# Attention and fp4 feed-forward on eight cores: weight tiles quantized one head pair ahead of their transposes, causal masks on VectorE instead of GpSimd, accumulators copied whole to SBUF

**Trace summary.** The page is one execution under the profiler, slowest core; times in us unless marked ns, Lnnn a source line. Parts: engine busy times, 40 slices in busy tenths (PEclk is TensorE's granted clock), DMA queues, the critical chain, the costliest instruction groups (busy, mean ns, idle before and its releaser), DMA issues.

```text
span 9162.9 us, 57077 instructions; the slowest of 8 cores (9126.1 to 9162.9 us)
## 1 busy us (share of the span) xinstructions
PE 3727.6 (41%) x12440; PEld 1301.4 (14%) x12440; DVE 4420.9 (48%) x7419; ACT 1591.8 (17%) x1818; POOL 735.6 (8%) x373
## 2 busy tenths in 40 slices
PE   2223223223323333433334325566355555545545
PEld 0000001001011111101101101112112212212112
DVE  5553453453443443244443542200587586685784
ACT  0101111112112122212221223355000000000000
POOL 0011011001001001100000001011000100101001
PEclk9655555555556556655655556777676877777777
DMA  1000000000000000000000000000200200100101
GB/s 61 15 26 25 22 19 24 16 24 22 18 20 23 13 20 21 19 15 19 23 24 19 19 28 12 10 9 9 69 19 17 71 23 25 59 30 29 57 21 39
DMA packets 209720, 236.15 MB, mean 26 GB/s; under 512 B 109672, under 2 KB 158952, under 8 KB 208232
## 3 DMA queue, kind: packets, MB, share of 16 engines
q1 hardware_dynamic: 88992, 164.78, 5.7%
q10 hardware_dynamic: 120400, 67.71, 2.3%
HBM read 164.76 MB, written 67.70 MB: 25 GB/s over the span
## 4 chain that ended last, share of the span: by engine, by line
DVE 47%; PE 20%; issue 10%; ACT 9%; DMA 6%; POOL 5%; DVEq 2%; ACTq 1%; SPq 1%; POOLq 0%
DVE f_qs_c L46 13%; PE ps_o L46 13%; DVE qs_c L46 12%; ACT expb L46 6%; POOL expb L46 4%; PE ps_a L46 4%; PE ps_b L46 3%; DVE f_qs_m L46 3%; DVE qs_m L46 2%; DMA dtsw<-dsw_d 2%; DVE t0f L46 2%; DVEq L45 2%; DVE bn L46 1%; DMA dsw_d<-dtmp 1%; DVE hq L46 1%
## 5 line engine op out<-in xcount | busy, mean ns | idle before, releaser
L46 PE MATMUL ps_o<-expb,VhX 128*128 128x512 bf16 x2304 | 871.1, 467 | 631.3 <-POOL expb L46 381.5
L46 DVE COPY dtmp<-ps_o 64x512 f32<-64x512 f32 x128 | 88.1, 688 | 2041.3 <-PE ps_o L46 1987.1
L46 POOL TENSOR_TENSOR expb<-expb,masks 128x1024 bf16<-128x1024 bf16 x256 | 541.4, 2115 | 5855.6 <-ACT expb L46 5841.3
L46 ACT ACTIVATE expb<-ps_a 128x1024 bf16<-128x1024 f32 x576 | 590.4, 1025 | 1954.4 <-PE ps_a L46 1831.9
L46 PE MATMUL ps_o<-identb,wcast 128*128 128x128 bf16 x664 | 164.6, 265 | 1869.8 <-DVE wcast L46 1734.7
L46 PE MATMUL ps_a<-wgb,xqT_S 128*128 128x512 bf16 (+1 forms) x1536 | 772.5, 503 | 123.5 <-DMA wub<-wquT_s 78.7
L46 PE MATMUL ps_b<-wub,xqT_S 128*128 128x512 bf16 (+1 forms) x1536 | 761.1, 496 | 0.0
L46 DVE SCALAR_TENSOR_TENSOR f_qs_c<-f_qs_aa,f_qs_c 128x512 f32<-128x512 f32 (+1 forms) x960 | 621.7, 648 | 102.0 <-DVE f_qs_c L46 2.8
L46 ACT ACTIVATE expb<-ps_b 128x1024 bf16<-128x1024 f32 x576 | 590.5, 1025 | 229.5 <-PE ps_b L46 203.2
L46 DVE SCALAR_TENSOR_TENSOR qs_c<-qs_aa,qs_c 128x1024 f32<-128x1024 f32 (+1 forms) x500 | 601.9, 1204 | 52.4 <-DVE qs_c L46 0.5
L46 PE MATMUL ps_a<-identb,hq 128*128 128x128 bf16 x704 | 105.5, 299 | 1106.7 <-DVE hqT L46 1078.7
(11 more groups left out here) (102 smaller groups left out, 4682.0 us busy)
## 6 DMA issues: line engine op xcount, KB each, us to landing
wgb<-wqgT_s SPq DMA_DIRECT2D x20, 1024.0 KB, 6.0
wub<-wquT_s SPq DMA_DIRECT2D x20, 1024.0 KB, 8.4
x_t<-L_attn_x SPq DMA_DIRECT2D x32, 512.0 KB, 4.4
dsw_d<-dtmp ACTq DMA_DIRECT2D x64, 256.0 KB, 2.0
dtsw<-dsw_d SPq DMA_DIRECT2D x128, 128.0 KB, 2.6
xr<-L_attn_x SPq DMA_DIRECT2D x32, 512.0 KB, 5.0
out<-o_sb ACTq DMA_DIRECT2D x32, 512.0 KB, 5.0
wtile<-L_ffn_w_gate SPq DMA_DIRECT2D x22, 512.0 KB, 4.8
```

Source lines behind the costliest of these rows:

```text
L46: r = getattr(self.e, name)(*a, **k)
```

**Old kernel.**

- median of 3 runs: 9167.93 us (9156.36 to 9173.02)
- profiled execution, time / span of its slowest core: 9164.42 / 9162.9 us
- spans of the 8 cores: 9126.1 to 9162.9 us
- busy share PE, DVE, ACT, POOL: 41%, 48%, 17%, 8%
- masks on GpSimd (POOL): 256, 541.4 us busy, mean 2115 ns
- exponentials on ScalarE (ACT): 2 x 576, mean 1025 ns
- granted TensorE clock, mean of the span: 0.651

**Computes.**

```python
xn = layernorm(x)                                 # per row, no gain
# attention: 16 query heads of 64, one shared key/value head, causal
y = layernorm(xn, ln_g, ln_b)
q = y @ w_q.T * scale * scale**0.5
k, v = split(y @ w_kv.T); k = k * scale**0.5
attn = softmax(where(causal, q @ k.T, -max))      # for each head
s = layernorm((attn @ v) @ w_out.T, lno_g, lno_b)
# feed-forward: inputs and weights quantized to fp4 in blocks of 16
h = silu(fp4(xn) @ fp4(w_gate).T) * (fp4(xn) @ fp4(w_up).T)   # 2816 wide
g = silu(fp4(h) @ fp4(w_down).T)
out = x + s * g
```

**Modification.**

- A weight tile is split into two parts: `w_tile_ve` loads and quantizes it into one of two slots of `wcast`, and `w_tile_pe` transposes and stores it. In front of a sweep the tile of the sweep before is transposed first, and then the next one is quantized. Both still stand ahead of the sweep in program order.
- The mask multiplication moves from GpSimd to VectorE, and covers only the first `128*(jj+1)` of 512 columns of each head for masked block `jj`.
- After the sweep both accumulators are copied whole to `aosb` in SBUF, which releases them; the row sums are stored from there by two DMAs instead of one, and the normalisation reads `aosb`.

The diff, without the parts that give `wcast` its slot index in the first weights' casts:

```diff
@@ -274,39 +273,44 @@
 
         self._wstage_free = 0
         self._wtile_free_po = 0
-        po = self.po
-
-        def w_tile(src, rt, rowlen, dstT):
-            nch = rowlen // 128
+
+        def w_tile_ve(src, rt, rowlen, dstT):
+            wslot = self._wslot
+            self._wslot ^= 1
             ld.wait(ve, self._wtile_free_po)
             nl = st_["Lwt"].dma(s["wtile"][:, :rowlen], src[sl(rt), :])
-            ve.wait(pe, self._wcast_free_pe)
+            ve.wait(pe, self._wcast_free_pe[wslot])
             for off in range(0, rowlen, 1024):
                 w = min(1024, rowlen - off)
                 self.quant(s["wtile"][:, off:off + w],
-                           s["wcast"][:, off:off + w], w,
+                           s["wcast"][:, wslot, off:off + w], w,
                            v_dma=(st_["Lwt"], nl))
             self._wtile_free_po = ve.n
+            return (rt, rowlen, dstT, wslot, ve.n)
+
+        def w_tile_pe(pend):
+            rt, rowlen, dstT, wslot, nq = pend
+            nch = rowlen // 128
             for glo in range(0, nch, 8):
                 ghi = min(glo + 8, nch)
                 ve.wait_dma(st_["Swsp"], self._wstage_free)
                 nev, npe = self.transpose_chunks(
-                    s["wcast"][:, glo * 128:ghi * 128], ghi - glo,
-                    lambda ch: s["xqTst"][:, 2, ch, :], self.ve.n)
-                self._wcast_free_pe = npe
+                    s["wcast"][:, wslot, glo * 128:ghi * 128], ghi - glo,
+                    lambda ch: s["xqTst"][:, 2, ch, :], nq)
+                self._wcast_free_pe[wslot] = npe
                 stq.wait(ve, nev)
                 self._wstage_free = st_["Swsp"].dma(
                     dstT[:, glo:ghi, sl(rt)],
                     s["xqTst"][:, 2, 0:ghi - glo, :])
 
-        tiles = ([(g["wg_d"], rt, C, g["wqgT_s"]) for rt in range(NJT)] +
-                 [(g["wu_d"], rt, C, g["wquT_s"]) for rt in range(NJT)] +
-                 [(g["wd_d"], rt, J, g["wqdT_s"]) for rt in range(NCC)])
-
-        def mk_tile(args):
-            return lambda: w_tile(*args)
-
-        self.wffn_parts = [mk_tile(a) for a in tiles]
+        self._w_tile_ve = w_tile_ve
+        self._w_tile_pe = w_tile_pe
+        self._w_pend = None
+        self._wslot = 0
+        self.wffn_parts = (
+            [(g["wg_d"], rt, C, g["wqgT_s"]) for rt in range(NJT)] +
+            [(g["wu_d"], rt, C, g["wquT_s"]) for rt in range(NJT)] +
+            [(g["wd_d"], rt, J, g["wqdT_s"]) for rt in range(NCC)])
 
     def p0_ve_part(self, t):
         ve, ld = self.ve, self.ld
...
@@ -498,23 +502,26 @@
                             simp[:, :, :].rearrange("p h q -> p (h q)"),
                             AF.Exp)
                 self._sim_free_ac[k % 2] = nex
-                pv_gate_po = 0
+                pv_gate_ve = 0
                 if k >= 4 * sup:
                     jj = k - 4 * sup
-                    po.wait(ac, nex)
-                    pv_gate_po = po.op(
-                        "tensor_tensor", ebuf, ebuf,
-                        s["masks"][:, jj, :].unsqueeze(1)
-                        .broadcast_to([128, 2, 512]), ALU.mult)
-                pend = (k, nex, pv_gate_po)
+                    hi = 128 * (jj + 1)
+                    ve.wait(ac, nex)
+                    pv_gate_ve = ve.op(
+                        "tensor_tensor", ebuf[:, :, :hi], ebuf[:, :, :hi],
+                        s["masks"][:, jj, :hi].unsqueeze(1)
+                        .broadcast_to([128, 2, hi]), ALU.mult)
+                pend = (k, nex, pv_gate_ve)
             npvm = emit_pv(*pend)
             ve.wait(pe, npvm)
             ve.wait_dma(st_["Sdsw"], self._dsw_free)
-            ve.op("tensor_copy", s["dtmp"][64:128, :], ao0[64:128, :])
-            ndt = ve.op("tensor_copy", s["dtmp"][0:64, :], ao1[0:64, :])
-            stq.wait(ve, ndt)
+            ve.op("tensor_copy", s["aosb"][:, 0, :], ao0)
+            naosb = ve.op("tensor_copy", s["aosb"][:, 1, :], ao1)
+            self._ao_free_ve[0] = naosb
+            stq.wait(ve, naosb)
             stq.wait_dma(st_["Ldt"], self._ld_dt)
-            ndw = st_["Sdsw"].dma(g["dsw_d"], s["dtmp"][:])
+            st_["Sdsw"].dma(g["dsw_d"][64:128, :], s["aosb"][64:128, 0, :])
+            ndw = st_["Sdsw"].dma(g["dsw_d"][0:64, :], s["aosb"][0:64, 1, :])
             self._dsw_free = ndw
             ld.wait_dma(st_["Sdsw"], ndw)
             ld.wait(ac, self._dtsw_free)
@@ -529,12 +536,12 @@
                         scale=-1.0)
             self._dtsw_free = nrb
             ve.wait(ac, nrb)
-            ve.op("tensor_tensor", s["AOn"][0:64, w, :], ao0[0:64, :],
-                  s["rb"][0:64, :], ALU.mult)
+            ve.op("tensor_tensor", s["AOn"][0:64, w, :],
+                  s["aosb"][0:64, 0, :], s["rb"][0:64, :], ALU.mult)
             naon = ve.op("tensor_tensor", s["AOn"][64:128, w, :],
-                         ao1[64:128, :], s["rb"][64:128, :], ALU.mult)
+                         s["aosb"][64:128, 1, :], s["rb"][64:128, :],
+                         ALU.mult)
             self._rb_free = naon
-            self._ao_free_ve[0] = naon
 
         aon_all = ve.n
         for sub in range(4):
@@ -606,8 +613,12 @@
                                 _h[ttv] = self.p0_ve_part(_b + ttv)
                             if ttp is not None:
                                 self.p0_pe_part(_b + ttp, _h[ttp])
+                        if self._w_pend is not None:
+                            self._w_tile_pe(self._w_pend)
+                            self._w_pend = None
                         if self.wffn_parts:
-                            self.wffn_parts.pop(0)()
+                            self._w_pend = self._w_tile_ve(
+                                *self.wffn_parts.pop(0))
                     return f
 
                 inject = [mk_both(0, None), mk_both(1, 0),
@@ -617,8 +628,12 @@
                 self.emit_sweeps(sup - 1, inject)
             if sup < NSUP:
                 self.emit_qhat(sup)
-        while self.wffn_parts:
-            self.wffn_parts.pop(0)()
+        while self.wffn_parts or self._w_pend is not None:
+            if self._w_pend is not None:
+                self._w_tile_pe(self._w_pend)
+                self._w_pend = None
+            if self.wffn_parts:
+                self._w_pend = self._w_tile_ve(*self.wffn_parts.pop(0))
 
     def emit_f(self):
         pe, ve, ac, po, ld, stq = (self.pe, self.ve, self.ac, self.po,
...
-                    s["wcast"] = sba("wcast", [128, 2816], BF16)
+                    s["wcast"] = sba("wcast", [128, 2, 2816], BF16)
...
-                    s["dtmp"] = sba("dtmp", [128, 512])
+                    s["aosb"] = sba("aosb", [128, 2, 512])
```

More of the change, by code:

```diff
@@ L87, in __init__ @@
         self._sg_free = 0
-        self._wcast_free_pe = 0
+        self._wcast_free_pe = [0, 0]
         self._psb0_free_ve = 0
@@ L253, in cast_transpose @@
                 ve.wait_dma(st_["Lwt"], nl)
-                ve.wait(pe, self._wcast_free_pe)
                 if scale_rows is None:
-                    ncst = ve.op("tensor_copy", s["wcast"][:, :C],
+                    ncst = ve.op("tensor_copy", s["wcast"][:, 0, :C],
                                  s["wtile"][:, :C])
@@ L259, in cast_transpose @@
                     lo, hi, sc_ = scale_rows
-                    ncst = ve.op("tensor_scalar", s["wcast"][lo:hi, :C],
+                    ncst = ve.op("tensor_scalar", s["wcast"][lo:hi, 0, :C],
                                  s["wtile"][lo:hi, :C], sc_, None, ALU.mult)
                     if hi < 128:
-                        ncst = ve.op("tensor_copy", s["wcast"][hi:128, :C],
+                        ncst = ve.op("tensor_copy", s["wcast"][hi:128, 0, :C],
                                      s["wtile"][hi:128, :C])
                 self._wtile_free = ncst
-                _, npe = self.transpose_chunks(
-                    s["wcast"][:, :C], NCC, lambda cc: dst[:, cc, sl(rt)],
+                _, npe0 = self.transpose_chunks(
+                    s["wcast"][:, 0, :C], NCC, lambda cc: dst[:, cc, sl(rt)],
                     ncst)
-                self._wcast_free_pe = npe
+                self._wcast_free_pe[0] = npe0
         cast_transpose(g["wq_d"], NCC, s["w_qT"], scale_rows=(0, 128, QSC))
@@ L464, in emit_sweeps, with emit_pv @@
             pend = None
-            def emit_pv(k, nex, pv_gate_po):
+            def emit_pv(k, nex, pv_gate_ve):
                 pe.wait(ac, nex)
-                if pv_gate_po:
-                    pe.wait(po, pv_gate_po)
+                if pv_gate_ve:
+                    pe.wait(ve, pv_gate_ve)
                 if k == 0:
```

**Effect.** Change in run time: -11.5%.

The changed kernel takes 8112.61 us (median of 8 runs, 8100.42 to 8139.26) against 9166.58 us (8 runs, 9156.36 to 9210.55): ratio 0.885, 95% interval 0.8832 to 0.8867, 1054 us less. The profiled execution has a span of 8137.7 us and took 8139.26 us, the slowest of the eight; the feed-forward stage of the core shown ran at a granted clock (the share of its full clock that TensorE was granted) of 0.71 in it, against 0.74 before, and took 2793 us against 2751. The attention stage carries all of the difference: the last eviction of its last sweep starts at 5344.9 us, before at 6412.3, 1067 us earlier.

What follows compares the result with a forecast made beforehand. The prediction took VectorE's weight-tile quantization in front of attention sweeps to be on the path that sets the end. Savings of 740 + 280 - 20 = 1000 us and a little more gave 8150 us, range 8020 to 8300.

Steps and rivals of the forecast that it cites:

- The quantization ends last in front of every sweep with a tile: Attention stage, between sweeps: weight-tile quantization on VectorE, about 17 us, is on the path that sets the end.
- It hides as far as the unmasked blocks of the sweep last, at 1.47 us a block: 740 us: Attention sweeps: quantizing the next tile on VectorE fits beside the unmasked blocks, before the first mask; 740 us hidden in all.
- Masks on VectorE cost 0.8 us and save 4.4 us a sweep, 280 us: Masked blocks ending each sweep: tail from first mask to eviction falls from 11.3 to nearly 7 us, 64 times 4.4.
- The early release of the accumulators gives almost nothing: Between sweeps: ScalarE has the logarithm of the sums queued ahead of the next exponentials, so almost nothing is gained.
- The second store costs perhaps 20 us: Row sums after each sweep: storing them by two DMAs instead of one costs perhaps 20 us in all.
- The slower kernel that it named: Attention sweeps: masks queued behind quantization stop them, nothing hides, TensorE stays at its lower clock; some 9500 us, slower 0.03.

**Why the prediction was right.**

The main cause of the 1054 us (9166.6 to 8112.6) is that the quantization of a feed-forward weight tile no longer stands in front of an attention sweep but beside it. Putting only that split into the kernel before took it from 9163.0 to 8226.9 us, 936 us less.

- *The quantization ends last in front of every sweep with a tile.* Right. In the kernel before 1688 us of TensorE's idle time, in 52 waits, ended with the quantization of one of the 52 feed-forward tiles, the round trip of the row sums included; in the changed kernel no wait in front of the transposes does.
- *It hides as far as the unmasked blocks of the sweep last, at 1.47 us a block: 740 us.* Right. With the masks already moved and the whole copies left out, adding the split took the kernel from 8835.6 to 8055.8 us, 780 us. Pair by pair, the forecast for the masks and the hidden part together was 4.4, 10.4, 16.4, 21.4 and 21.4 us in the first five query blocks, and the timelines show 5.6, 11.9, 16.8, 21.8 and 22.1. In the first three blocks a pair ends up at the same 39 us however long its sweep is: there the quantization and the steps around it on VectorE set the pace. In the fourth, also at 39 us, VectorE already waits 0.9 to 2.4 us for the first masked block. The pairs with a w_down tile saved 33.1 us in the sixth block (33.4 forecast) and 35.5 in the seventh (39.4 forecast), the one place clearly below the forecast. A higher granted clock has little part in it: from a sweep's first exponential to its first mask the fifth block's pairs take 22.5 us before and 22.4 after, those of the last block 37.5 and 36.7.
- *Masks on VectorE cost 0.8 us and save 4.4 us a sweep, 280 us.* Right in kind, somewhat small. A mask took 0.49 us, and the masks alone took the kernel from 9163.0 to 8835.6 us, 327 us or 5.1 us a sweep. The prediction's own mask prices, 2.19 us before and 0.8 after, would give 5.6 us for four masks; why it took 4.4 it does not say. The 0.8 us were scaled from a product with f32 inputs (1.23 us for 1024 columns); the bf16 mask over 1024 columns took 0.69.
- *The early release of the accumulators gives almost nothing.* Right. With the two stores kept but the whole copies and the release undone the kernel took 8121.6 us, the changed one 8112.6: 9 us, less than the changed kernel's runs spread. The next exponential waits in ScalarE's queue behind the reciprocal of the row sums, whose data come back from HBM, so a free accumulator has nothing to take in.
- *The second store costs perhaps 20 us.* The term furthest off: 57 us, by the changed kernel and the same with the whole copies undone and one store (8055.8 us); the second store put back by itself cost 66. The prediction gives no working for the 20. The store lies on the round trip of the row sums in all 64 pairs: summed over the pairs, the time from the eviction to the normalisation is 624.8 us with two stores and 572.7 with one.

The measured terms, the masks first, the split on top of them and then the second store, give 327 + 780 - 57 = 1050 us; forecast was 1000 and a little more, measured 1054. That the total came so close is in part luck: two gains were 47 and 40 us larger than forecast and the cost 37 us larger. The terms are not independent, and the order matters: the split alone gave 936 us, 156 more than on top of the masks, and the masks on top of the split are worth 171 us (8226.9 to 8055.8) instead of 327. With the masks on GpSimd the masked blocks run beside the quantization too, so that the split hides more; with the masks on VectorE they queue behind it. The prediction counted the hiding room only up to the first mask, and so did not count these 156 us twice. The slower kernel that it named, with masks queued behind the quantization and nothing hidden, came true only where a sweep has next to no unmasked blocks: in the first query block the queueing is seen, and the pair still is no slower than before.

What moving the masks is worth therefore differs from pair to pair. Where the quantization is exposed, VectorE's masks stand behind it (TensorE waits 16.45 us for the first one in the first query block), and by that reading giving 24 such sweeps, those of the first two query blocks and of the w_down tiles, back to GpSimd should have gained 160 us. It gained nothing that shows (8105.4 us against 8112.6), because a GpSimd mask stops VectorE for about as long as it runs: in the first query block four masks stretched the quantization from 17.0 to 24.0 us. With these masks cut to their needed columns the stretch there fell to 3.8 us and the kernel to 8037.6 us, faster than the change itself.

**What to carry to other kernels.**

When an in-order engine waits for a long step on another one, emit the consumer of the last step's result before the producer of the next, and count the room up to the first later instruction that the busy engine itself must serve. Before a buffer is released earlier, look at what its next writer waits for; and before one store on a round trip is split in two, price the second by that trip and not by its bytes. Singly measured parts add up only if they do not hide in the same stretch: measure each with the other one in place.

**What the runs showed of the hardware.**

A GpSimd mask and most of VectorE's quantizing products hold each other up. With the split alone, beside a mask of 2.1 us, a VectorE product of 128 x 64 elements took 1.75 us instead of 0.20, one of 128 x 1024 with two inputs 3.18 instead of 1.23, and the mask was held up in its turn: two of them took 5.14 us instead of 4.37. In the changed kernel, with the masks on VectorE and the sweep's matmuls and exponentials running, the quantization took its 17.0 us, so it is not the sweep's other traffic.

The Trainium skill says as much in SBUF — State Buffer, section "Who interferes with whom": a VectorE instruction with two SBUF inputs contends with a GpSimd instruction that reads SBUF, one in a two-port mode contends with GpSimd too, and whichever issues first keeps the shared ports for its whole instruction while the other is blocked. The trace agrees: 1.5 to 2.0 us of stretch against a mask of 2.1.

Between two sweeps of the last block, a store of 256 KB split into two halves of 128 KB holds ScalarE's queue for 1.10 us instead of 0.33 and delays the loads behind it by 0.86 us. The Trainium skill, in DMA: Bandwidth & Descriptors, section "Rules for kernel authors", advises one transfer over 128 partitions rather than two over halves, since they share the same engines; the runs agree with the advice, with 57 to 66 us over 64 pairs, and do not show the reason.
